# Blank products on TensorE in the waits of the first preparation and of the last layer

## The edit

A zeroed bfloat16 tile of 128 x 512 is added, and TensorE multiplies a 128 x 128 part of it with the whole, into a bank of the transposes, a fixed number of times ahead of some units. Nobody reads the results. The order of the real units stays as it was.

```diff
+        blank = sb("blank", [128, T], BF16)
...
+            def keep_on(count):
+
+                for _ in range(count):
+                    pe.matmul(t_bank[0][:], blank[:, 0:128], blank[:], start=True, stop=True)
+
+            pe.wait_ge(s_blank, 1)
+            keep_on(14)
             pe.wait_ge(s_ident, 16)
             make(MADE0, "a_xt")
             pe.wait_ge(s_ffn, N_FFN)
-            for name in BATCH_UNITS[1:5]:
+            keep_on(5)
+            make(MADE0, "a_r")
+            make(MADE0, "a_k")
+            keep_on(4)
+            make(MADE0, "a_v")
+            keep_on(14)
+            make(MADE0, "l_xt")
+            pe.wait_ge(s_const, N_CONST)
+            keep_on(2)
+            for name in ("lat0", "lat1", "imp"):
                 make(MADE0, name)
-            pe.wait_ge(s_const, N_CONST)
-            for name in BATCH_UNITS[5:-2]:
+            keep_on(10)
+            for name in ("tr_q", "tr_k"):
                 make(MADE0, name)
...
             features(NOW0, "k1_n", wl_s[:, 0:128], m_ck[:])
-            for name in BATCH_UNITS[-2:]:
-                make(MADE0, name)
+            keep_on(6)
+            make(MADE0, "codes")
+            keep_on(3)
+            make(MADE0, "gather")
             chosen_projections(NOW0, 0)
             pe.wait_ge(s_masks, 2)
+            keep_on(4)
 
             slots(NOW0, range(CUT))
...
             project(END, -1)
-            for name in FIN_UNITS:
+            for name, count in zip(FIN_UNITS, (14, 5, 0, 4)):
+                keep_on(count)
                 finish(END, name)
...
+            dve.memset(blank[:], 0.0).then_inc(s_blank, 1)
             dve.memset(gk_s[:], 1.0).then_inc(s_cvt, 1)
```

More of the change, by code:

```diff
@@ L242, in macaron_kernel @@
                                           "rank", "code", "codel", "onehot", "selb")}
-        s_xz = sem("s_xz")
+        s_xz, s_blank = sem("s_xz"), sem("s_blank")
         s_zero, s_gb, s_ident, s_ffn, s_scaled = (sem(n) for n in ("s_zero", "s_gb", "s_ident", "s_ffn", "s_scaled"))
```

## The computation

```python
x = x + 0.5 * ffn(layernorm(x))
x = x + attn(layernorm(x))      # 16 heads; causal, 32 chosen tokens, causal with other keys; gated sum, projected
x = x + 0.5 * ffn(layernorm(x))

def ffn(x):                     # x_prev: x one token back
    r = sigmoid((mu_r * x + (1 - mu_r) * x_prev) @ W_r.T)
    k = (mu_k * x + (1 - mu_k) * x_prev) @ W_k.T
    return r * (square(relu(k)) @ W_v.T)
```

## Baseline

| what | value |
|---|---|
| time, median of 3 runs | 1634.5 us (1634.48 to 1635.63) |
| the profiled execution: its own time / its span | 1633.06 us / 1631.3 us |
| busy share: TensorE, GpSimd, VectorE, ScalarE | 97%, 82%, 76%, 60% |
| granted clock of TensorE, mean of the span | 0.982 |
| granted clock at 20 to 30, 30 to 40, 40 to 50, 50 to 60 us | 0.50, 0.67, 0.50, 0.62 |
| granted clock at 120 to 200 us, in the loop | 1.00 |
| granted clock at 1610 to 1620, 1620 to 1631.3 us | 0.67, 0.65 |
| TensorE busy at 20 to 30, 1610 to 1620 us | 4.40, 2.42 us |
| first scores of the attention / last product of it | 56.38 us / 1610.19 us, about |

### Profiler output for the unedited kernel

One profiled execution on the slowest core, in us unless ns is written; L12 is line 12 of the kernel. 1 busy time (PEld: TensorE's weight loads), 2 busy tenths in 40 slices (PEclk: granted clock), 3 DMA queues, 4 the chain that ended last, 5 costly groups with the idle time before them and its releaser, 6 DMA issues.

```text
span 1631.3 us, 31465 instructions
## 1 busy us (share of the span) xinstructions
PE 1576.5 (97%) x10038; PEld 1030.6 (63%) x10038; DVE 1247.8 (76%) x3435; ACT 972.2 (60%) x2936; POOL 1337.4 (82%) x1257
## 2 busy tenths in 40 slices
PE   4999999999999999999999999999999999999995
PEld 2556666666666666666666666666666666666663
DVE  4678787788778787778868878778877879777763
ACT  2456565666557565566566666566556666556662
POOL 1588898888888898887988889888888889888883
PEclk7799999999999999999999999999999999999997
DMA  2421222221321222221221222221232221222220
GB/s 74 118 52 47 62 79 63 60 54 43 95 61 49 60 55 80 58 63 47 77 72 51 53 58 73 74 60 47 51 93 55 57 60 45 82 66 75 66 56 7
DMA packets 96963, 101.90 MB, mean 62 GB/s; under 512 B 37408, under 2 KB 55072, under 8 KB 96800
## 3 DMA queue, kind: packets, MB, share of 16 engines
q1 hardware_dynamic: 95248, 98.93, 23.0%
q10 hardware_dynamic: 1552, 0.95, 0.2%
HBM read 27.95 MB, written 2.10 MB: 18 GB/s over the span
## 4 chain that ended last, share of the span: by engine, by line
PE 75%; DVE 16%; POOL 6%; issue 2%; ACT 1%; DMA 1%; SPq 1%; POOLq 0%; DVEq 0%; ACTq 0%
PE bank L596 26%; PE bank L617 13%; PE bank L502 9%; PE bank L628 8%; PE bank L498 7%; POOL probs L980 4%; DVE negmax L1268 3%; PE bank L601 2%; DVE probs_t L1282 2%; PE bank L639 2%; DVE negmax L1263 1%; PE bank L712 1%; PE bank L492 1%; PE bank L650 1%; DVE p L1253 1%
## 5 line engine op out<-in xcount | busy, mean ns | idle before, releaser
L980 POOL TENSOR_SCALAR probs<-probs,linv 128x256 f32<-128x256 f32 (+3 forms) x1024 | 1122.2, 1108 | 221.9 <-DVE linv L1291 218.3
L791 ACT ACTIVATE probs<-bank,negmax 128x256 f32<-128x256 f32 (+3 forms) x1024 | 534.5, 527 | 518.6 <-DVE negmax L1268 399.9
L596 PE MATMUL bank<-heads 96*128 96x128 f32 (+3 forms) x2048 | 667.0, 438 | 0.0
L1268 DVE TENSOR_REDUCE negmax<-bank 128x1 f32<-128x128 f32 (+2 forms) x768 | 367.2, 505 | 152.8 <-PE bank L604 95.6
L596 PEld LDWEIGHTS bank<-heads 96*128 96x128 f32 x2048 | 319.9, 191 | 160.4 <-issue 133.2
L617 PEld LDWEIGHTS bank<-ident,probs 128*128 128x128 f32 x2560 | 288.6, 141 | 169.6 <-issue 135.8
L617 PE MATMUL bank<-ident,probs 128*128 128x128 f32 x2560 | 385.7, 273 | 6.5 <-ACT probs_t L806 3.9
L791 ACT ACTIVATION_READ_ACCUMULATOR probs<-bank,negmax 128x1 f32 x1024 | 203.5, 199 | 0.0
L1282 DVE COPY probs_t<-bank 128x512 f32<-128x512 f32 (+2 forms) x384 | 179.6, 495 | 1.8 <-PE bank L617 1.8
L806 ACT ACTIVATE probs_t<-bank 128x128 f32<-128x128 f32 (+2 forms) x384 | 159.7, 454 | 1.8 <-PE bank L617 1.8
L1263 DVE TENSOR_REDUCE negmax<-bank 128x2 f32<-128x512 f32 x128 | 87.9, 686 | 52.1 <-PE bank L601 50.0
(11 more groups left out here) (164 smaller groups left out, 1883.6 us busy)
## 6 DMA issues: line engine op xcount, KB each, us to landing
heads<-heads SPq DMA_DIRECT2D x768, 64.0 KB, 2.0
wcs_s<-in_wc SPq DMA_DIRECT2D x32, 256.0 KB, 3.0
wcw_s<-in_wc SPq DMA_DIRECT2D x32, 256.0 KB, 2.7
heads<-k_out SPq DMA_DIRECT2D x128, 64.0 KB, 2.0
ksh<-s_out SPq DMA_DIRECT2D x384, 4.0 KB, 1.7
wq_s<-in_wq SPq DMA_DIRECT2D x32, 144.0 KB, 2.4
heads<-m_ck SPq DMA_DIRECT2D x32, 128.0 KB, 2.1
x_all<-in_x SPq DMA_DIRECT2D x8, 256.0 KB, 4.5
```

The lines of the kernel that those rows point to most:

```text
L596: pe.matmul(o[:, at:at + w], qh[:, h * T + qt * 128:h * T + w], (k1h, kwh)[a][:, h * T:h * T + w], start=(at == 0), stop=False)
L791: m = act.activation(probs[:, p + at:p + at + w], s_bank[S_BANK[n]][:, at:at + w], ACT.Exp, bias=negmax[:, r:r + 1], accum_out=lsum[:, i:i ...
L980: m = pool.tensor_scalar(cols, cols, linv[:, i + j:i + j + 1], None, ALU.mult)
L1268: m = dve.tensor_reduce(negmax[:, r:r + 1], src[:, at:at + w], axis=AX.X, op=ALU.max, negate=True)
```

## On the chip

About level: a run takes 0.28% less time than it did.

The changed kernel took 1631.06 us in the median of 12 runs (1628.42 to 1633.44), the kernel before 1635.62 us in 12 runs beside it (1634.22 to 1636.83). The ratio is 0.9972, with a 95% interval of 0.9964 to 0.9980: 4.6 us less, by the interval 3.3 to 5.9 us. The forecast was 1626.0 us, 8.5 us less. The profiled execution of after took 1629.78 us, with a span of 1628.0 us.

What follows compares the result with a forecast made beforehand. TensorE's half-clock links were taken to bound the preparation and last layer; 9.0 us there plus 2.4, less 0.9 for blanks and 2.0 for links staying halved, gave about 8.5 us less: 1626.0 us, range 1622.8 to 1630.5.

Steps and rivals of the forecast that it cites:

- What bounds these stretches: First preparation and last layer: a chain of small units across engines, TensorE's links at 1.2 GHz; blanks should hold 2.4 GHz.
- The last layer: Halved transposes and products of the last layer run full: about 2.4 us less, as 0.5 and 1.9.
- The early links of the preparation: Preparation: transposes give 0.5 us, first two products 1.9, second transposes 0.5, latent products about 1.6.
- VectorE's row: From 30 us to the codes VectorE is busy 9.32 of 10 us, so query products give only about 0.2.
- The price of a blank: A blank takes about 0.24 us full, 0.48 halved; only the four ahead of the loop cost, about 0.9 us.
- The step that failed: End of the preparation: codes, gather, chosen keys, first window keys and first scores give about 4.3 us at full clock.
- Deductions for links that stay halved: Another 2 us taken off the gain, since full blanks leave about that much of the long wait idle.
- The way to a slower time: Clock falls anyway, halved blanks overrun waits (6.7 us in 5.32): costs about 4 us, 1638.5 us; slower 0.03.

Runs made afterwards that it cites:

- late blanks: Changed kernel keeping only the blanks from the query transposes on (10, 6, 3 and 4), the others left out: 1634.15 us, ratio to the kernel before 0.9999.

## Review

### Why the prediction was wrong

The prediction forecast 8.5 us less; 4.6 us (3.3 to 5.9) were measured. Point by point:

**What bounds these stretches: right.** It said that the float32 links of the first preparation and of the last layer run at 1.2 GHz, and that blanks ahead of them would bring 2.4 GHz. In the changed kernel's profile the granted clock is 1.00 in place of 0.50 at 20 to 30 us; the 512-column product takes 1.02 us in place of 1.91, the transposes 0.66 in place of 1.12, the latent products 1.57 in place of 2.90. The query transposes and query products stayed halved in spite of ten blanks ahead of them (1.09 and 5.68 us).

**The last layer: right.** It forecast 2.4 us. With the last layer's blanks alone the kernel took 1632.79 us, 0.9986 of before, 2.3 us; the trace shows the stretch from the last projection to the last product 2.19 us shorter.

**The early links of the preparation: right in the profiled execution, but not steady.** First products, transposes and latent products were to give 4.5 us up to VectorE's long row of work. In the profile that row starts 4.38 us earlier. In a variant of the changed kernel in which VectorE waits for one load of x at the loop's entry and not for seven, with the same blanks, it started only 2.5 us earlier than in the same variant without blanks (27.79 against 30.27 us), because the clock rose and fell at other links.

**VectorE's row: right for the codes.** The query products were to give only about 0.2 us, as VectorE is busy without a break there. They stayed at 5.68 us, and the codes still came 4.37 us earlier. With the blanks from the query transposes on alone, the query transposes took 0.65 us in place of 1.09, and the codes came at 47.34 us, no earlier than before (47.31). Only the row of copies answered to faster query products: in the variant with the narrower wait the first four of the six products took 2.84 us (3.75 with the blanks from the query transposes on alone), and the row started 12.78 us behind VectorE's first work on the latents, against 13.72 in the kernel before.

**The price of a blank: right.** Four of them ahead of the loop hold TensorE from 47.69 to 48.55 us, 0.86 us; 0.9 was forecast.

**The step that failed: "Codes, gather, chosen keys, first window keys and first scores give about 4.3".** Net of the four blanks ahead of the loop that was 3.4 us of the forecast. It is worth nothing that the runs can show. With the blanks from the query transposes on alone the kernel took 1634.15 us, 0.9999 of before (0.9990 to 1.0008). The links got shorter, but the first scores also need the copies that spread queries and keys over the heads' buffers. SyncE issues sixteen of them in one row, about 0.63 us each, and the first scores start 1.49 us behind the last issue, both in the changed kernel (row's end 50.18, scores 51.67) and with these blanks alone (54.14, 55.63). In the kernel before that would have been 55.66 us, and TensorE came at 56.38 by itself: only 0.7 us of slack stood behind the halved clock. The prediction took TensorE's list of links for the chain, and didn't look at the queue of copies that ends at the same scores. **This is the main cause of the missing gain, and it is shown by putting the row out of the way:** with four of the sixteen copies issued by ScalarE, the same blanks gave 2.5 us (1633.24 us, 0.9982 of before, against 1635.75 us with no blanks and the same move), while that move alone gave 1.0000 of before. The scores then started at 53.84 us, straight behind the window keys.

The Trainium skill, "DMA: Bandwidth & Descriptors", section "Rules for kernel authors", says that spreading DMAs over several issuing engines brings no bandwidth and only saves the sequencer's issue time. The trace agrees as far as it goes: the same copies were made, and what changed was SyncE's time to issue them, a row of 7.72 us in place of about 10.

**Deductions for links that stay halved: the place was not foreseen, and that the sum comes near is partly luck.** The prediction took 2 us off in general. In the profile the new wait of 2.10 us ahead of the first scores was followed by products at half clock, 2.00 and 1.76 us in place of 1.65 and 1.02, and that cost 1.1 us of lead (4.71 to 3.57 us). With the blanks from the query transposes on alone the same place cost 1.2 us (0.75 us ahead of before at the first scores, 0.41 behind at the first transposes of probabilities). So these blanks did not only fail to gain there; by opening that wait they seem to have cost the early blanks 1.1 us. That the changed kernel does better without them was not run.

Without the failed term the forecast is 8.5 - 3.4 = 5.1 us, inside the measured interval. **What the 4.6 us are made of:** 2.3 us of the last layer, by the run with its blanks alone; nothing clear of zero of the late blanks, by the run with those alone; and so about 2.3 us of the early blanks, which is a difference and was not run by itself. Why these give 2.3 and not 4.4 is not settled in full.

The two profiled executions are 3.28 us apart, and there the lead goes as follows: 1.1 us with the fallen clock at the first scores, 1.2 us where VectorE waits for loads of x at the loop's entry (3.57 to 2.37 us), and 1.3 us between there and the last projection (2.37 to 1.09 us), for which no cause was found except about 0.6 us at its end, where four transposes took 1.11 us in place of 0.66 and the last sum 3.83 in place of 3.71; the last layer then brings 2.2 us.

The 1.2 us at the loop's entry are hardly the blanks' doing: from the first of the six loads of x to VectorE's next work it took 8.65 us in before and 9.87 in the changed kernel, but 9.63 and 9.61 in the two kernels with the late blanks alone and the last layer's blanks alone, which have none of the early ones. It fits that when that wait was made narrower in both kernels, their distance was 4.2 us (1628.62 and 1624.45; 4.9 us by the ratios), and not 5.5 or more, though five runs of each don't rule that out. Executions in which the clock comes late, as in that variant's profile, would lower the gain as well; how often they occur is open.

**The way to a slower time** (fourteen halved blanks overrunning their waits) didn't come: the fourteen ahead of the second transposes left 3.09 us of the wait idle, and those of the last layer 2.30 us.

### What to carry to other kernels

Blanks that hold the clock shorten TensorE's links only; before their gain is added up, follow every other input of the instruction at which the links end, also rows of DMA issues on another engine's queue, and take the lesser slack as the ceiling. Here 0.7 us of slack stood where 4.3 us were counted, and the wait that the shorter links opened was followed by products at half clock. At the end of the span there is nothing behind the links to wait for, and there the gain came whole.

### What the runs showed of the hardware that was not expected

With the same work ahead of it the clock doesn't rise at the same place in every execution. The fourteen blanks at the very start, begun at 1.17 us both times, took 4.55 us in the changed kernel's profile and 5.59 in that of its variant with a narrower wait at the loop's entry; the first products behind the next five blanks took 1.16 and 1.72 us. Kernels without early blanks show it too: the last product of the first feed-forward layer (eight instructions) took 1.16 us in the profile of the kernel before, and 2.07 in that of the kernel with the last layer's blanks alone.

An idle time of 3.07 us ahead of the first transposes was followed by four at 0.63 us, at the full clock; one of 2.10 us ahead of the first scores was followed by products at half of it (2.00 us). The length of one idle time alone doesn't tell whether the clock falls.

The Trainium skill, "TensorE: Matmul & The Clock Gate", section "What's actually happening", says that the gate's observation runs freely and doesn't start with the kernel, so that the number of slow products differs from run to run. The two times of the same fourteen blanks, 4.55 and 5.59 us, fit that.
